# A Perceiver layer on one core: opening banks, the last key block in fours, MLP low parts one step later, expert chunks earlier, and unread products of ones on TensorE

## The chip, the cores and the metric

The kernel runs on one core of a Trainium2 chip. The metric is the time of one execution on the device, in microseconds (us). Names used below: PE is TensorE's matmul side and PEld its weight loads, DVE is VectorE, ACT is ScalarE, POOL is GpSimd, SP is SyncE, which here only issues transfers (DMAs).

## What is computed

A sequence `x` of 256 tokens with 512 features attends to a context of 25088 rows, then runs through a convolution with a linear recurrence and a gated MLP, and then through a causal attention whose three projections and output are mixtures of 16 experts. All is float32. Cut to what matters:

```python
x = x + xattn(layernorm(x), ctx, ctx)             # 16 heads of 32, softmax over 25088 keys, then w_o
y = rmsnorm(layernorm(x)) ; u = layernorm(x) + conv3(y) + scan(y)
x = x + u + (silu(n(u) @ w_gate + b_gate) * (n(u) @ w_up + b_up)) @ w_down + b_down   # n: rmsnorm, 2048 wide
z = layernorm(x) ; rw = softmax over the chosen of 16 experts of (normalized z @ sim - sigmoid(gates))
q, k, v = (sum over e of rw[e] * (z @ proj[e]) for proj in (q_proj, k_proj, v_proj))  # 16 x 64 wide
x = x + sum over e of rw[e] * (causal_attention(q, k, v) @ o_proj[e])
```

## The kernel before

Each engine has its own list of instructions, written out by hand and run in order; semaphores (`wait_ge`, `then_inc`) tie the lists together. Nothing plans or reorders the work. A large product is made of three products of rounded parts: each operand is split into a high part (ACT copies it into a rounded format) and a low part (DVE subtracts the high part from the whole); high by high, low by high and high by low are summed in PSUM, the eight-bank memory into which TensorE writes.

**Opening.** SP loads `x`, the weights and the first two context blocks of 512 rows. PE turns the normalized `x` (L582) and makes the queries (L596, result in banks 2 and 3, read by DVE in L1217, which signals `q_biased`). The list `STEPS` orders the rest on PE, ACT and DVE: K0, K1, K2, S0, K3, S1, S2, V0, S3, V1, M, V2, V3. K*n* and V*n* are four products each, of the first block's keys and values (`project`, L608 and L605; 12 matmuls of 512 columns each). ACT and DVE take a key product out of its bank (L1004, then L1227, which signals `kl_done`), DVE takes a value product out (L1234, `v_done`). S*n* (L621) scores a sample of the keys, whose maxima DVE reduces (L1253); M turns the maxima, and SP passes them on through two small transfers (L402, L404). The eight products use banks 7 and 6 in turn (`start_bank`), and each waits until the product two before it has been taken out of the bank.

**Main part.** 49 blocks of 512 keys. For each, PE interleaves scores (L635; 16 slots a block, two banks to a slot), the next block's value and key products, and the weighted sums (L647); ACT makes the exponentials (L997) and DVE sums them (L1242). `attend_block` in its branch `last` does the last block: scores of two slots, weighted sums of the two slots before, and in between products with `pick` (L682, `denominators`) that sum the exponentials over partitions. Eight such groups of four matmuls are made: four sum what DVE has added up, and one more for each of the last four slots, which DVE leaves out (`ADDED`).

**Middle.** `finish` inverts the denominators (L1286) and multiplies by `w_o` (L754, four channel groups `g` for two token halves `t`). DVE adds `x` (L1365), takes moments (L1359, L1361), ACT takes a root (L1098), DVE scales to `y0` and `z` (L1374), PE turns both (L797, L804), ACT copies them out of PSUM (L1103, L1112) and scales (L1107, L1109); DVE does the recurrence (L1381), the convolution (L1385, L1389) and two additions (L1394, L1398).

**MLP.** 16 steps `f` over the hidden width. PE makes gate and up of a step (L855, 24 matmuls of 256 columns) and, two steps behind, the product with `w_down` (L833, `down`, 6 matmuls of 512). DVE scales (L1420), ACT takes silu (L1124), DVE multiplies (L1424), ACT makes the high part of the hidden values (L1129), DVE the low part (L1429). In 11 of the 16 steps DVE then also makes the low part of a weight chunk (L1337, `lo_part`), and ACT its high part (L1084).

**Experts.** DVE takes moments again, PE turns `z3` (L871), makes the logits (L880) and six products with expert weights (L923). DVE works out the routing (L1471 to L1501), and for each product multiplies by the routing weights (L1513) and sums over experts (L1518). A small attention follows (L888 to L938), a transpose of its mixture (L944) and the output product (L955).

Of the kernel before, what the change touches and what calls it, by code (L numbers as in the profile page):

```python
# [27 lines left out]
P = 128  # L28
T = 256
# [33 lines left out]
ADDED = SLOTS * NB - KT  # L63
# [9 lines left out]

def start_bank(kind, n):

    return 7 - PRODUCTS.index((kind, n)) % 2
# [12 lines left out]
def perceiver_layer(nc, x_d, ctx_d, wq_d, wk_d, wv_d, wo_d, rows_d, small_d, wgate_d, wup_d, wdown_d, wproj_d, oproj_d,  # L89
                    out_d):  # L90
    with ExitStack() as es:
# [183 lines left out]
        class Run:  # L275
# [13 lines left out]
            def sums(self, b):  # L289
# [21 lines left out]
        (var_rooted, zT_copied, squared, msq_rooted, gate_done, z3T_copied, gated_exp, qkT_copied,  # L311
         escores_scaled, pr_ready, prT_copied) = (sem(n) for n in (
             "var_rooted", "zT_copied", "squared", "msq_rooted", "gate_done", "z3T_copied", "gated_exp",
# [3 lines left out]
        taps_made, yT_copied, y_scaled, scanned, left_added, right_added, state_added = (sem(n) for n in (  # L317
            "taps_made", "yT_copied", "y_scaled", "scanned", "left_added", "right_added", "state_added"))
# [46 lines left out]
        def _(sp):  # L365
# [76 lines left out]
            with general_path(sp):  # L442
# [17 lines left out]
                move(again)  # L460

# [105 lines left out]
        def _(pe):  # L567

            def open_sums(zeros):

                for bank in (4, 5):
                    mm = pe.matmul(ps[:, bank, :], zeros[:, 0, 0:P], zeros[:, 0:2, :].rearrange("p h q -> p (h q)"),
                                   start=True, stop=True)
                return mm

            pe.wait_ge(pad_set, 1)
            open_sums(q_pad)
            pe.wait_ge(ident_set, 2)
# [33 lines left out]
            def sample_scores(g):  # L612
# [39 lines left out]
            def begin(r):  # L652

                pe.wait_ge(ctx_lo_done, CT * (r.past + 1))
                for kind, n in STEPS:
# [6 lines left out]
                    if kind in "KV":  # L662
                        i = PRODUCTS.index((kind, n))
                        if i >= 2:
                            before, m = PRODUCTS[i - 2]
                            pe.wait_ge(kl_done if before == "K" else v_done, 4 * r.past + m + 1)
                        if (kind, n) == ("V", 0) and r is first_run:
# [23 lines left out]
            def attend(r):  # L691

                def attend_block(b, first, last, load):
                    if last:
# [4 lines left out]
                        for k in range(PAIRS):  # L699
                            for s in (2 * k + 2, 2 * k + 3):  # L700
                                if s < SLOTS:
                                    scores(r, b, s)
                            for s in (2 * k, 2 * k + 1):
                                weighted_sum(r, b, s)
                                if s // KT == G - 1:
                                    for j in range(HG):
                                        mm = denominators(G - 1, j, probs(s)[:, j, :])
                            if k == 0:
                                pe.wait_ge(summed, r.sums(b))
                                sum_denominators(G - 1, True)  # L710
                            elif k in (3, 5, 7):
                                g = (k - 3) // 2
                                pe.wait_ge(summed, r.sums(b) + KT * (g + 1))
                                mm = sum_denominators(g)
                        mm.then_inc(dens_made, 1)
# [19 lines left out]
            def finish(r):  # L735
# [13 lines left out]
                for g in range(G):  # L749
                    pe.wait_ge(attn_normed, G * r.before + g + 1)  # L750
                    for t in range(QT):
                        if r is first_run and g == 0 and t == 1:
                            pe.wait_ge(flag_ready, 1)
                        mm = pe.matmul(ps[:, 6 + t, :], attnT[:, g, t * P:(t + 1) * P], wo_sb[:, g, :], start=(g == 0),  # L754
                                       stop=(g == G - 1))
                        if g == G - 1:
                            mm.then_inc(projected, 1)
# [35 lines left out]

            for t in range(QT):
# [7 lines left out]
            for t in range(QT):  # L802
                for c in range(CT):
                    mm = pe.transpose(ps[:, c // 2, (c % 2) * T + t * P:(c % 2) * T + (t + 1) * P],  # L804
                                      z[:, t, c * P:(c + 1) * P], ident[:, :])
# [778 lines left out]
```

## Time and profile before

| | |
|---|---|
| median of 3 runs (lowest to highest) | 2044.21 us (2042.7 to 2044.54) |
| the profiled execution, its own time | 2044.4 us |
| its span, first to last instruction | 2042.7 us |
| PE, PEld, DVE, ACT busy | 98%, 78%, 72%, 53% |
| share of PE in the chain that ended last | 92% |
| mean granted clock of TensorE | 0.992 |

The chain that ended last is followed back from the last instruction, at each step to what released it. The granted clock is the share of TensorE's full 2.4 GHz that it was given; 0.50 is its lower level, 1.2 GHz.

### The profile page before, as it was taken

The page shows a single profiled execution, that of the slowest core. Times are in us where ns is not written, and L with a number is a line of the kernel's source. Part 1 is how long each engine was busy: PE and PEld are TensorE (multiplying, and loading weights), DVE is VectorE, ACT ScalarE, POOL GpSimd, SP SyncE. Part 2 cuts the span into 40 slices and gives each one's busy share as a digit, 9 for nine tenths or more (in the row PEclk, how much of TensorE's full clock was granted, in tenths as well). Part 3 has the DMA queues.
Part 4 walks back from the last instruction along what each step waited for, and adds up shares of the span by engine and source line. Part 5 has one row for each costly group of instructions (what it writes and reads, how often), then busy time and mean ns, then how long its engine had stood idle before and what let it go on. Part 6 is the DMA issues. An engine that isn't in the chain of part 4 may idle for free.

```text
span 2042.7 us, 40597 instructions
## 1 busy us (share of the span) xinstructions
PE 1993.7 (98%) x15073; PEld 1585.6 (78%) x15073; DVE 1472.2 (72%) x1572; ACT 1073.5 (53%) x1279; POOL 18.8 (1%) x23
## 2 busy tenths in 40 slices
PE   8999999999999999999999999999999999996987
PEld 6877787778777877787778777877877787774876
DVE  5777777777777777777777777777777777767676
ACT  3555555555555555555555555555555555546451
POOL 1000000000000000000000000000000000001000
PEclk9999999999999999999999999999999999998999
DMA  6444445445444454454444544544445445438220
GB/s 205 123 114 118 100 112 133 101 102 125 113 116 100 113 133 99 100 130 113 112 103 113 130 99 101 132 113 110 106 113 127 100 102 134 111 73 293 83 83 11
DMA packets 112807, 234.79 MB, mean 115 GB/s; under 512 B 20129, under 2 KB 21889, under 8 KB 106497
## 3 DMA queue, kind: packets, MB, share of 16 engines
q1 hardware_dynamic: 112770, 234.32, 46.1%
q8 instruction: 21, 0.34, 0.1%
q14 instruction: 16, 0.13, 0.0%
HBM read 77.95 MB, written 0.54 MB: 38 GB/s over the span
## 4 chain that ended last, share of the span: by engine, by line
PE 92%; DVE 5%; ACT 2%; DMA 1%; issue 1%; SPq 0%; DVEq 0%; ACTq 0%
PE ps L605 26%; PE ps L608 26%; PE ps L635 19%; PE ps L647 17%; DMA arena<-in_wv 1%; PE ps L923 1%; PE ps L955 1%; DVE wgate_r L1337 1%; DVE wdown L1518 0%; DVE wdown_r L1337 0%; DVE wup_r L1337 0%; DVE x_sb L1420 0%; ACT x_sb L1124 0%; DVE arena L1424 0%; DMA wgate<-in_wgate 0%
## 5 line engine op out<-in xcount | busy, mean ns | idle before, releaser
L1242 DVE TENSOR_TENSOR arena<-arena 128x1024 f32<-128x1024 f32 x392 | 480.3, 1225 | 387.8 <-ACT arena L997 367.0
L997 ACT ACTIVATE arena<-ps 128x1024 f32<-128x1024 f32 x392 | 380.9, 1024 | 468.8 <-PE ps L635 388.0
L1242 DVE TENSOR_TENSOR arena<-arena,probs_high 128x1024 f32<-128x1024 f32 x388 | 475.1, 1225 | 56.6 <-ACT probs_high L997 32.1
L635 PEld LDWEIGHTS ps<-q_stack,k_stack 97*128 97x128 f32 x3136 | 421.2, 190 | 67.1 <-issue 40.3
L635 PE MATMUL ps<-q_stack,k_stack 97*128 97x256 f32 x3136 | 449.9, 286 | 1.6 <-ACT arena L997 0.8
L997 ACT ACTIVATE probs_high<-ps 128x1024 f32<-128x1024 f32 x392 | 380.0, 1025 | 115.9 <-DVE arena L1242 79.0
L608 PE MATMUL ps<-ctx_high,w_split 128*128 128x512 f32 x1568 | 394.0, 393 | 2.6 <-DVE k_split L1227 2.6
L605 PE MATMUL ps<-w_split,ctx_high 128*128 128x512 f32 x1568 | 392.8, 392 | 0.0
L608 PEld LDWEIGHTS ps<-ctx_high,w_split 128*128 128x128 f32 x1568 | 282.6, 189 | 53.7 <-DVE k_split L1227 3.0
L605 PEld LDWEIGHTS ps<-w_split,ctx_high 128*128 128x128 f32 x1568 | 281.7, 189 | 50.6
L1004 ACT ACTIVATE k_split<-ps,small 128x512 fp32r<-128x512 f32 x196 | 135.0, 689 | 244.2 <-PE ps L608 244.2
L608 PE MATMUL ps<-staging_r,w_split 128*128 128x512 f32 x784 | 210.1, 390 | 0.0
L605 PE MATMUL ps<-w_split,staging_r 128*128 128x512 f32 x784 | 209.6, 389 | 0.0
L647 PE MATMUL ps<-arena 128*32 128x256 f32 x3136 | 189.9, 382 | 0.0
L647 PE MATMUL ps<-probs_high,arena 128*32 128x256 f32 x3136 | 188.0, 379 | 0.0
L1227 DVE SCALAR_TENSOR_TENSOR k_split<-ps,small,k_split 128x512 fp32r<-128x512 f32 x196 | 146.9, 750 | 46.4 <-ACT k_split L1004 46.4
L608 PEld LDWEIGHTS ps<-staging_r,w_split 128*128 128x128 f32 x784 | 147.7, 188 | 30.8
L605 PEld LDWEIGHTS ps<-w_split,staging_r 128*128 128x128 f32 x784 | 147.1, 188 | 30.6
L647 PEld LDWEIGHTS ps<-arena 128*32 128x32 f32 x3136 | 91.7, 109 | 84.5 <-issue 33.8
L647 PEld LDWEIGHTS ps<-probs_high,arena 128*32 128x32 f32 x3136 | 101.6, 110 | 67.2
L1234 DVE TENSOR_TENSOR arena<-ps,rows 128x512 f32<-128x512 f32 x196 | 134.0, 684 | 5.6 <-PE ps L605 5.6
L1269 DVE TENSOR_TENSOR staging_r<-staging,ctx_high 128x512 fp32r<-128x512 f32 x188 | 128.1, 681 | 0.0
(222 smaller groups left out, 736.7 us busy)
## 6 DMA issues: line engine op xcount, KB each, us to landing
k_stack<-k_split SPq DMA_DIRECT2D x1176, 128.0 KB, 2.5
staging<-in_ctx SPq DMA_DIRECT2D x49, 1024.0 KB, 5.5
wup<-in_wup SPq DMA_DIRECT2D x2, 2048.0 KB, 12.6
wup<-in_wproj SPq DMA_DIRECT2D x2, 2048.0 KB, 10.8
wgate<-in_wgate SPq DMA_DIRECT2D x1, 3072.0 KB, 15.9
wdown<-in_wdown SPq DMA_DIRECT2D x1, 3072.0 KB, 24.3
wgate<-in_wproj SPq DMA_DIRECT2D x1, 2048.0 KB, 8.9
oproj<-in_oproj SPq DMA_DIRECT2D x1, 2048.0 KB, 13.5
```

The lines of the kernel that those rows point to most:

```text
L605: mm = pe.matmul(ps[:, bank, :], context(b, s)[:, c, n * P:(n + 1) * P], w_sb[:, 2 + w, c, :], start=(i == 0), stop=(i == len(terms) - 1))
L608: mm = pe.matmul(ps[:, bank, :], w_sb[:, w, c, n * P:(n + 1) * P], context(b, s)[:, c, :], start=(i == 0), stop=(i == len(terms) - 1))
L635: mm = pe.matmul(ps[:, 2 * (s % 2) + j // 2, (j % 2) * T:(j % 2 + 1) * T], stk[0:STACK, HG * g + j, kt * P:(kt + 1) * P], q_stk[0:STACK, H ...
L647: mm = pe.matmul(ps[j * DH:(j + 1) * DH, 4 + g // 2, (g % 2) * T:(g % 2 + 1) * T], v_sb[:, b[1], kt, (HG * g + j) * DH:(HG * g + j + 1) * DH],
L923: mm = pe.matmul(ps[:, PROJ_BANK[i] + half, :], z_part[:, c, t * P:(t + 1) * P], w_part[:, c, :], start=(n == 0 and c == 0), stop=(n == 2 ...
L955: mm = pe.matmul(ps[:, 2 + t, :], m[:, e, t * P:(t + 1) * P], w[:, e, :], start=(i == 0 and e == 0), stop=(i == 2 and e == ET - 1))
L997: act.activation(probs(s), ps[:, 2 * (s % 2):2 * (s % 2) + 2, :], ACT.Exp, scale=SCALE).then_inc(exp_done, 1)
L1004: act.activation(k_sb[:, 0, g, :], ps[:, bank, :], ACT.Identity, bias=par("b_k")[:, g:g + 1]).then_inc(kh_done, 1)
L1227: v.scalar_tensor_tensor(k_sb[:, 1, g, :], ps[:, bank, :], par("b_k")[:, g:g + 1], k_sb[:, 0, g, :].bitcast(F32), ALU.add, ALU.subtract).t ...
L1234: v.tensor_tensor(v_sb[:, b[1], kt, :], ps[:, bank, :], rows[:, 0, :], ALU.add).then_inc(v_done, 1)
L1242: v.tensor_tensor(acc[:, HG * g:HG * (g + 1), :], acc[:, HG * g:HG * (g + 1), :], probs(s), ALU.add).then_inc(summed, 1)
L1269: v.tensor_tensor(context(b, 1)[:, c], staging[:, b[1], c], context(b, 0)[:, c].bitcast(F32), ALU.subtract).then_inc(ctx_lo_done, 1)
```

## The change

**Opening.** The eight products use three banks by a table, and `left_by` names the product whose bank one takes over. K2 goes to bank 3 and waits for the query bias in place of K0's low key part; S1, which writes to that bank, waits for K2's. ACT makes one exponential of a constant after the maxima.

**Last block.** Scores and weighted sums go in groups of four slots. DVE sums 14 slots instead of 12, so two groups of matmuls with `pick` fall away.

**Middle.** `w_o` goes by token half, and the moments of the first half are taken before the second half's addition. ACT takes the root ahead of the high part of the first gate chunk. `z` is turned by plain products with the identity, into banks 0 to 3, and PE adds the recurrence's state there with four more products; one ACT copy and four DVE additions go.

**MLP and experts.** The low part of the hidden values is made one step later, while silu runs (`h_low`). Two pieces of DVE work on `x1` and the first expert chunks move to other steps. The moments of `x2` go by half. The third expert weight's two high parts (ACT) and two low parts (DVE) are made ahead of the routing instead of after it.

**Products of ones.** `idle_products` multiplies a 128x128 tile of ones by itself into a bank that nobody reads: 18 and 5 in the opening, 20 before `y0` is turned, 24 after the state products, 24 and 8 around the turning of `z3`, 10 and 12 around the small attention's last product.

```diff
+START_BANKS = [7, 6, 3, 7, 6, 7, 6, 7]
-    return 7 - PRODUCTS.index((kind, n)) % 2
+    return START_BANKS[PRODUCTS.index((kind, n))]
+def left_by(kind, n):
+    i = PRODUCTS.index((kind, n))
+    same = [m for m in range(i) if START_BANKS[m] == START_BANKS[i]]
+    return PRODUCTS[same[-1]] if same else None
...
+            def idle_products(n, bank):
+                for _ in range(n):
+                    pe.matmul(ps[:, bank, 0:P], ones[:, :], ones[:, :], start=True, stop=True)
...
+            pe.wait_ge(ones_set, 1)
+            idle_products(18, 7)
             pe.wait_ge(pad_set, 1)
             open_sums(q_pad)
+            idle_products(5, 7)
...
+                if g == 1:
+                    pe.wait_ge(kl_done, 3)
...
+                        elif n == 2:
+                            pe.wait_ge(q_biased, 1)
...
-                        for k in range(PAIRS):
-                            for s in (2 * k + 2, 2 * k + 3):
+                        for g in range(G):
+                            for s in range(KT * g + 2, KT * g + 6):
                                 if s < SLOTS:
                                     scores(r, b, s)
-                            for s in (2 * k, 2 * k + 1):
+                            if g > 0:
+                                pe.wait_ge(summed, r.sums(b) + KT * g)
+                                sum_denominators(g - 1, g == 1)
+                            for s in range(KT * g, KT * (g + 1)):
                                 weighted_sum(r, b, s)
...
+                for t in range(QT):
+                    if r is first_run and t == 1:
+                        pe.wait_ge(flag_ready, 1)
+                    for g in range(G):
...
+            idle_products(20, 5)
             for t in range(QT):
                 pe.wait_ge(y0_ready, t + 1)
...
+            for c in range(CT):
+                pe.wait_ge(scanned, c + 1)
+                pe.matmul(ps[:, c, 0:T], ident[:, :], state[:, c, :], start=False, stop=True, skip_group_check=True
+                          ).then_inc(z_turned, 1)
+            idle_products(24, 5)
...
+            root(scales[:, :, :], var_ready, var_rooted, 2)
             gate_hi_part(0)
-            root(scales[:, :, :], var_ready, var_rooted, 2)
...
+                v.wait_ge(z_turned, c + 1)
+                v.tensor_tensor(xinT[:, c, :], ps[:, c, 0:T], conv[:, c, :], ALU.add).then_inc(xin_ready, 1)
...
+                if f >= 1:
+                    h_low(f - 1)
                 v.wait_ge(gate_done, f + 1)
...
             expert_lo(1, 1)
+            expert_lo(2, 0)
+            expert_lo(2, 1)
...
-                    if i < 2:
-                        expert_lo(2, i)
-                    elif i < 4:
+                    if i in (2, 3):
                         oproj_lo_part(i - 2)
```

How the instructions stand on the two engines that matter, at three places. A row is line, operation, output tile, input tiles, shape and count; `ps` is PSUM; the changed kernel's line numbers are its own.

PE, start of the last block, before (`q_stack`: scores, `arena`: weighted sums, `pick`: denominators):

```order
L635 MATMUL ps<-q_stack,k_stack 128x256 x16
L647 MATMUL ps<-arena 32x256 x8
L682 MATMUL ps<-arena,pick 32x256 x4
L635 MATMUL ps<-q_stack,k_stack 128x256 x8
L647 MATMUL ps<-arena 32x256 x8
```

The same place in the change:

```order
L656 MATMUL ps<-q_stack,k_stack 128x256 x24
L668 MATMUL ps<-arena 32x256 x16
L656 MATMUL ps<-q_stack,k_stack 128x256 x16
L706 MATMUL ps<-arena,pick 32x256 x4
L668 MATMUL ps<-probs_high,arena 32x256 x16
```

Six slots are scored before the first weighted sum instead of four, and four slots at a time instead of two.

DVE, first step of the MLP and the start of the second, before (`x_sb`: scaling, `arena`: product with silu, `arena_r`: low part of the hidden values, `wdown_r`: low part of a weight chunk):

```order
L1420 TENSOR_TENSOR x_sb<-ps,arena 128x512
L1424 SCALAR_TENSOR_TENSOR arena<-x_sb,small 128x256
L1429 TENSOR_TENSOR arena_r<-arena,arena_r 128x256
L1337 TENSOR_TENSOR wdown_r<-wdown,staging_r 128x2048
L1420 TENSOR_TENSOR x_sb<-ps,arena 128x512
```

The same in the change:

```order
L1440 TENSOR_TENSOR x_sb<-ps,arena 128x512
L1446 SCALAR_TENSOR_TENSOR arena<-x_sb,small 128x256
L1367 TENSOR_TENSOR wdown_r<-wdown,staging_r 128x2048
L1440 TENSOR_TENSOR x_sb<-ps,arena 128x512
L1433 TENSOR_TENSOR arena_r<-arena,arena_r 128x256
L1446 SCALAR_TENSOR_TENSOR arena<-x_sb,small 128x256
```

The first step's low part now stands behind the weight chunk and behind the second step's scaling.

PE, from the product with `w_o` to the first gate product, before:

```order
L754 MATMUL ps<-staging,early 128x512 x8
L766 UNCONDITIONAL_BRANCH
L797 MATMUL ps<-ident,early 128x128 x8
L804 MATMUL ps<-ident,arena 128x128 x8
L855 MATMUL ps<-early_r,gate_hi 128x256 x4
```

The same in the change (`ones`: the unread products; L830: the state products):

```order
L776 MATMUL ps<-staging,early 128x512 x8
L787 UNCONDITIONAL_BRANCH
L583 MATMUL ps<-ones 128x128 x20
L819 MATMUL ps<-ident,early 128x128 x8
L826 MATMUL ps<-ident,arena 128x128 x8
L830 MATMUL ps<-early,ident 128x256 x4
L583 MATMUL ps<-ones 128x128 x24
L882 MATMUL ps<-early_r,gate_hi 128x256 x4
```

The products of ones stand in PE's list ahead of the transposes and of the gate product, which can't start before they are through.

## Rows read from the trace of the kernel before

**Rows 1.** Busy time in three stretches: length; per engine busy us (instructions); granted clock; DMA.

```profile
51.13:1836.79 1785.66, 1785.66 (x13825) 1415.84 (x13825) 1303.89 (x1347) 966.33 (x1149) 0.00 (x0) 1.00 0.47 112
1836.79:1858.77 21.98, 21.09 (x256) 13.68 (x256) 14.70 (x13) 17.23 (x18) 0.71 (x1) 1.00 0.83 274
1887.69:1893.04 5.35, 5.35 (x25) 5.35 (x26) 0.79 (x3) 1.17 (x4) 0.00 (x0) 0.53 0.05 15
```

**Rows 2.** The chain that ended last, opening: start us, length us, engine, line, count.

```profile
22.16 1.23 DVE arena L1217
28.27 4.61 PE ps L608 x12
32.87 0.84 PE ps L621 x8
59.75 2.75 PE ps L605 x12
66.20 3.59 PE ps L647 x64
```

**Rows 3.** PE in time order: start, length, line, operation, shapes, records [idle before, releaser].

```profile
10.70 9.48 PE L596 MATMUL ps<-arena 128*128 128x256 f32 x32
...
51.13 1.21 PE L635 MATMUL ps<-q_stack,k_stack 97*128 97x256 f32 x8 [0.78 <-DVE arena L1234]
...
1862.45 7.13 PE L754 MATMUL ps<-staging,early 128*128 128x512 f32 x16
1874.97 1.97 PE L797 MATMUL ps<-ident,early 128*128 128x128 f32 x8 [5.38 <-DVE early L1374]
...
1897.48 1.03 PE L819 MATMUL ps<-ident,staging 128*128 128x128 f32 x8
...
1945.48 0.64 PE L855 MATMUL ps<-early_r,gate_hi 128*128 128x256 f32 x4
...
1948.35 0.40 PE L833 MATMUL ps<-staging_r,arena_r 128*128 128x512 f32 x1
```

**Rows 4.** DVE in time order: opening, then the middle.

```profile
16.96 2.49 DVE L1207 TENSOR_TENSOR staging_r<-staging,ctx_high 128x512 fp32r<-128x512 f32 x4
...
1870.42 1.43 DVE L1359 BATCH_NORM_STATS2 stats<-early 128x6 f32<-128x512 f32 x2
...
1884.14 1.42 DVE L1394 TENSOR_TENSOR early<-early 128x256 f32<-128x256 f32 x4
```

**Rows 5.** SP in time order, opening: transfers issued.

```profile
34.07 7.64 SPq L394 DMA_DIRECT2D k_stack<-k_split  x12
...
46.62 0.28 SPq L404 DMA_DIRECT2D q_stack<-max_dram  x1
```

**Rows 6.** ACT in time order, two slots of the last block.

```profile
1842.36 1.94 ACT L997 ACTIVATE probs_high<-ps 128x1024 f32<-128x1024 f32 x2 [1.07 <-PE ps L635]
```

**Rows 7.** The chain that ended last, from the last block on.

```profile
1841.23 0.43 PE ps L682 x8
...
1870.69 1.91 ACT gate_hi L1084
1872.62 1.28 ACT L1098
...
1887.69 5.36 PE ps L855 x24
...
1897.50 0.70 DVE x_sb L1420
...
1900.17 2.20 DVE wdown_r L1337
...
1967.61 0.70 DVE early L1443
...
1974.96 7.19 PE ps L923 x24
...
2027.72 11.73 PE ps L955 x48
```

More of the change, by code:

```diff
@@ L62 @@
 PAIRS = SLOTS // 2
-ADDED = SLOTS * NB - KT
+ADDED = SLOTS * NB - 2
 DENS = 7
@@ L1016, in begin @@
                                        scale=-1.0).then_inc(max_negated, 1)
+                act.activation(fewcol[:, 7, 0:1], ones[:, 0:1], ACT.Exp)
                 act.wait_ge(q_stacked, 16 * STACK_DMAS)
@@ L1151, in _ @@
             act.activation(z3T, ps[:, 2:4, :], ACT.Copy).then_inc(z3T_copied, 1)
+            for half in range(2):
+                hi_part("wv_e", chunk(wproj_hi[2], half), chunk(wproj[2], half))
             act.wait_ge(shifted, 1)
             act.activation(route[:, 5], route[:, 4], ACT.Exp).then_inc(gated_exp, 1)
-            for half in range(2):
-                hi_part("wv_e", chunk(wproj_hi[2], half), chunk(wproj[2], half))
             hi_part("oproj", oproj_hi, oproj[:, :, :])
@@ L1272, in sum_block @@
                 def sum_block(b, first, last, load):
-                    for s in range(SLOTS - KT if last else SLOTS):
+                    for s in range(SLOTS - 2 if last else SLOTS):
                         sum_exps(r, b, s, first)
@@ L1354, in oproj_lo_part @@
                 lo_part("oproj", oproj_lo[:, part, :], oproj[:, part, :], oproj_hi[:, part, :], 1)
-            def moments(src):
-                for t in range(QT):
-                    chained(v.bn_stats(stats[:, t, :], src[:, t, :]))
-                for t in range(QT):
-                    chained(v.bn_aggr(mv[:, t, :], stats[:, t, :]))
             for t in range(QT):
@@ L1408, in _, with h_low @@
             v.wait_ge(rinv_ready, 1)
-            for f in range(FT):
-                if f == 2:
-                    v.wait_ge(sum_turned, 1)
-                    for t in range(QT):
-                        chained(v.tensor_tensor(x1[:, t, :], x1[:, t, :], ps[:, 2 + t, :], ALU.add))
-                if f == 4:
-                    for t in range(QT):
-                        chained(v.tensor_tensor(x1[:, t, :], x1[:, t, :], rows[:, 1, :], ALU.add))
+            def h_low(f):
+                v.wait_ge(h_hi_done, f + 1)
+                if f >= H_RING:
+                    v.wait_ge(down_used, f - H_RING + 1)
+                v.tensor_tensor(h_lo[:, f % H_RING, :], hT[:, f % H_RING, :], h_hi[:, f % H_RING, :].bitcast(F32),
+                                ALU.subtract).then_inc(h_lo_done, 1)
+            for f in range(FT):
                 v.wait_ge(gate_made, f + 1)
@@ L1438, in _ @@
                     down_lo(f // CF + 1 if f == 2 else f // CF)
-                if f in (FT - 3, FT - 1):
-                    expert_lo(0, (f - FT + 3) // 2)
+                if f == 3:
+                    v.wait_ge(sum_turned, 1)
+                    for t in range(QT):
+                        chained(v.tensor_tensor(x1[:, t, :], x1[:, t, :], ps[:, 2 + t, :], ALU.add))
+                if f == CF + 3:
+                    for t in range(QT):
+                        chained(v.tensor_tensor(x1[:, t, :], x1[:, t, :], rows[:, 1, :], ALU.add))
+                if f in (FT - 3, FT - 2):
+                    expert_lo(0, f - FT + 3)
+            h_low(FT - 1)
             for t in range(QT):
```

82 lines of the change are left out of this document (33 added, 49 removed).

## The prediction

> **What bounds the kernel now.** I read the busy time by stretch first. From the first scores to the last block PE is busy in all of 1785.66 us [rows 1]: 48 blocks of 37.2 us that no part of the change touches, so I cost the main part at nothing. That leaves 51.1 us ahead of it and 206 us behind it, where an edit is worth what it takes off the chain of waits. There I read the chain [rows 2, 7] and then each engine in time order [rows 3 to 6]. The reader is to see two kinds of loss. One is waiting: PE stands idle until DVE or ACT has made something. The other is TensorE's clock: behind a long idle stretch it is at its lower level, as in the first gate product, whose 24 matmuls took 5.36 us at a granted clock of 0.53 [rows 1, 7], while the same 24 matmuls in a later step took 1948.35 - 1945.48 = 2.87 us [rows 3]. The sum below is made against the profiled execution, 2044.4 us, which is 0.2 us over the median shown.
>
> **Price of a product of ones.** No row shows a 128x128 by 128-column product. A float32 product leaves two records (L754: 8 products, 16 records). 512 columns cost 7.13/16 = 0.446 us a record [rows 3], so 128 columns a quarter, 0.11; eight transposes of 128 columns at the full clock cost 1.03/8 = 0.13 with their drain [rows 3]. Two records: 0.22 to 0.26 us, and I take 0.22, since these products follow each other without a drain. At the lower clock the transposes cost 1.97/8 = 0.25 a record [rows 3], 0.49 a product. There is a rule against the change: the Trainium skill ("TensorE: Matmul & The Clock Gate", Part 3, "The mechanism") says that a weight load overlaps matmuls in flight only when its row group differs, and all these products use all rows. Its load time (columns over 1.2 GHz, same page) would then add 0.11 us to each record, 98 products in the tail would cost some 21 us more, and by that estimate the time would be 2043 us. The trace disagrees: the transposes also load 128 columns for each 128 that they move, and took 0.13 in all.
>
> **Opening, -5.1.** Before, the chain has a hole ahead of K2, which waits for K0's low key part and then runs 4.61 us instead of 2.75 [rows 2], because the clock has fallen. Three banks remove that wait: K2 now needs the query bias, done at 22.16 + 1.23 = 23.4 [rows 2]. K0 can start when the context's low parts are done, 16.96 + 2.49 = 19.45 [rows 4]. PE now ends the query product at 20.2 [rows 3]; with the clock raised earlier by 23 products of ones its 32 records of 256 columns cost about 32 x 0.223 = 7.1 instead of 9.48, so it ends near 18.5 even if the products delay it by 1 us. From 19.5, PE has eight products at 2.75, four samples at 0.84 and the turn of the maxima (0.1): 25.5 us, to 45.0; then V3 must be taken out, as before (the 0.78 idle ahead of the first scores, rows 3): 45.9. I find no hole left: K2 would start at 25.0, behind the bias; K3 at 28.6, just behind K0's low part, done when K2 starts today (28.27); S1 at 31.4, where K2's low part, two ACT and DVE turns behind, should be done near 30.5. On SP, the stacking of the first keys still ends at 34.07 + 7.64 = 41.7 [rows 5]; the two transfers of the maxima come behind it and should land near 45.5, just in time. First scores at 46.0 instead of 51.13. The bounds: -5.5 if hand-overs are shorter; -3.2 if the clock falls in the pause between 18.5 and 19.5 and K0 costs 1.9 more, as K2 did. The early exponential only moves a table load into idle time.
>
> **Last block, +0.8.** Two groups with `pick` go: 2 x 0.43 = 0.86 [rows 7]. But a slot's scores take two of four banks, so the third and fourth of a group must wait for the exponentials of the first two. A slot is about 0.6 (1.21/2, rows 3), an exponential 0.97 (1.94/2, rows 6). In a group of four, the first two scores end at 1.15; the third waits until about 1.8, the fourth until 2.75, and ends at 3.3; denominators 0.43, four weighted sums 3.59/2 = 1.8 [rows 2]: 5.5 us, in which PE stands idle for 1. Slots 0 to 5 take 5.1 (four exponentials in a row), their sums 1.8, two full groups 11, and the last group, with only two slots to score and three lots of denominators behind, 4.8: 22.7 against 21.98 [rows 1]. What hid the exponentials was the weighted sums between every two slots. Bounds: -0.9 (nothing but the saving), +1.5.
>
> **Middle, -5.3.** By token half, the first half's moments hide behind the second half of `w_o` (half of 7.13): half of 1.43 and of two aggregations, 0.9 [rows 4]. With the root ahead of the gate chunk, its table load of 1.28 [rows 7], which ACT does before it waits (it follows the copy without a pause), falls into the wait: `y0` comes 2.2 us earlier, near 1872.8. But 20 products started at 1869.6 (1862.45 + 7.13) end at 1874.0, so PE takes up `y0` 1.2 late, and turns it in 1.03 instead of 1.97 [rows 3]: -2.0. DVE then loses one of its four-part additions, 1.42 [rows 4], of which the chain gains 1.3; the state products run under the convolution on DVE. So the gate product could start 3.3 earlier, at 1884.4; 24 products behind the last state product (near 1879.6) end at 1884.9: -2.8. At the full clock it gains 5.36 - 2.87 = 2.5: -5.3 at the first scaling, 1892.2 instead of 1897.50 [rows 7]. Bounds: -5.8 (no overshoot), -4.
>
> **MLP, -6.4.** Today the loop runs from 1897.50 to 1967.61, 70.1 us [rows 7], and in the chain scaling, silu, product, high part, low part and a weight chunk's 2.20 follow each other in most steps: 2.67 from 1897.50 to 1900.17, and 2.20, 4.9 a step. With the low part under silu, DVE's step falls to about 1.8 + 2.2 = 4.0, and PE's own step is more: 2.87 for the gate and 6 x 0.229 = 1.38 (2.75/12, rows 2) for `down`, 4.25. So PE becomes the bound. The first `down` waits for the low part, which is now late: 1.8 + 2.2 + 0.7 + 0.4 = 5.1 behind the first scaling. Behind it stand 16 `down` and 13 gate products, 59.4; the first half of the result is ready 0.7 before the end. 63.8 instead of 70.1, about -6.4 with the chunk that no longer stands ahead of the addition. Bounds: -6.5, -3 (DVE still sets the pace in half of the steps).
>
> **To the expert products, +1.0.** The moments by half and the full-clock transposes gain about 2 here, but 24 products (5.3) end 1.6 behind `z3`, and 8 more (1.76) end 0.5 behind its high part. From `x2` to the first expert product 8.3 instead of 1974.96 - 1967.61 = 7.35 [rows 7]. Bounds: 0, +1.6.
>
> **Experts, -7.3.** The first product's 24 matmuls cost 24 x 0.229 = 5.5 instead of 7.19 [rows 7]: -1.7; but the two low parts moved ahead of the logits (2 x 2.20) hold DVE 0.7 longer: -1.0. They no longer stand between the first two sums over experts: -4.4, since DVE alone is the bound there. At the end the transposes of the mixture and the start of the output product run at the full clock (-0.9 and 11.73 - 48 x 0.229 = -0.8), the hand-over by half gains the other transposes' 0.6, and 12 products overshoot by 0.4: -1.9. Bounds: -8, -4.5.
>
> Sum: -5.1 + 0.8 - 5.3 - 6.4 + 1.0 - 7.3 = -22.3, 2044.4 - 22.3 = 2022.1 us.
>
> **The rivals.** (1) The products of ones don't raise or hold the clock: they run at 0.49 us and stand in PE's list ahead of work that is ready. 98 of them in the tail are 98 x 0.27 = 26 us longer than in my sum, and the full-clock gains (2.5 + 1.7 + 0.9 + 0.9 + 0.8 = 6.8) go: 2055 us, slower. For it: the 20 start 1 us before data is there, and stretches that idle today lie between. Against: behind the gate product and the sum of squares, plain products both, the transposes of 1897 ran at the full clock [rows 3]. It decides from 0.22 + 22.3/98 = 0.45 us a product; a load standing ahead of each record even at the full clock (about 0.11 for each, 0.44 a product) would give 2043.7, no change, and is what the rule above comes to. (2) The DVE and ACT chain still paces the MLP, because a wait of one step replaces the other: -3 instead of -6.4, 2025.5. Against it: 4.0 is under 4.25, though by little. (3) The clock falls ahead of K0, or a bank wait is left in the opening: 2024. For it: PE does pause there. (4) The products cost 0.22 but the clock falls in spite of them, so that gate, expert and output products start cold: 2022.1 + 6 = 2028.
>
> **How the numbers follow.** Chances: my sum as it stands 0.60; rival 2 0.14; rival 3 0.14; rival 4 0.07; rival 1 0.05, of which 0.01 for the loads with no change. All good bounds together are 2017.7 (-26.7); the poor ones (-11.6) give 2032.8; since they won't all meet I take 2018.5 to 2030, which holds all but rival 1 and chains of mishaps. About 0.2% (4.1 us) is what a measurement of this kernel can tell from no change. All cases but rival 1 are faster by more: 0.95 faster, 0.01 the same, 0.04 slower.
>
> **What would show it.** In the profile after: first scores near 46 and a K2 of 2.75; the last block near 22.7, with pauses of PE ahead of each third and fourth slot; products of ones at 0.22; a first gate product of 2.9; MLP steps of 4.25 without PE idle; weighted sums over experts 3.2 apart for the first two. I would be wrong if a product of ones costs 0.3 or more, or if the MLP loop stays over 66 us.

## The result and the profile after

The changed kernel took 2034.0 us (median of 6 runs, 2033.59 to 2035.58) against 2044.08 us (6 runs, 2041.82 to 2046.42) for the kernel before on the same chip: a ratio of 0.9948, 95% interval 0.9939 to 0.9958. It is 10.1 us faster, more than the 4.1 us that the prediction counted as no change, but 12 us short of the forecast 2022.1 and 4 us above the range. The profiled execution took 2034.29 us with a span of 2032.5 (2042.7 before).

By stages, each read between the same two instructions in both traces, the differences add up to the measured -10.2 us of span.

| stage | from, to (after) | forecast | measured |
|---|---|---|---|
| opening | start, first scores 46.83 | -5.1 | -4.3 |
| main part | 46.83, 1832.40 | 0 | -0.1 |
| last block | 1832.40, inversion of the sums at 1857.53 | +0.8 | +3.1 |
| middle | 1857.53, first scaling 1898.54 | -5.3 | +2.3 |
| MLP | 1898.54, `x2` 1962.94 | -6.4 | -5.7 |
| to the experts | 1962.94, first expert product 1971.37 | +1.0 | +1.1 |
| experts | 1971.37, span's end | -7.3 | -6.6 |

The middle alone accounts for 7.6 of the 12 us, the last block for 2.3. ("The inverted sums" below is the start of that inversion on DVE.) The windows that answer to [rows 1] are the main part, the last block and the first gate product (columns as there):

```profile
46.83:1832.40 1785.57, 1785.57 (x13824) 1416.78 (x13824) 1304.29 (x1345) 965.04 (x1148) 0.00 (x0) 1.00 0.47 112
1832.40:1857.53 25.13, 22.24 (x244) 14.09 (x240) 17.15 (x14) 17.08 (x17) 0.27 (x1) 0.93 0.80 267
1890.94:1893.91 2.97, 2.97 (x28) 2.97 (x26) 0.19 (x1) 0.58 (x2) 0.00 (x0) 1.00 0.02 6
```

The main part is the same. The gate product has the full clock, as forecast. The last block, though it has two groups of `pick` less, is longer, and its mean granted clock is 0.93 instead of 1.00.

The chain that ended last, from the end of the output projection on (start, length, what; it answers to [rows 7]; L583 is the product of ones, L819 the transposes of `y0`, L882 gate and up, L860 `down`, L1440 the scaling, L1367 low parts of weights, L1541 the product with routing weights):

```profile
1868.35 1.61 issue
1869.96 1.72 PE ps L583 x13
1871.68 3.79 issue
1875.46 4.59 PE ps L583 x27
1880.06 0.89 PE ps L819 x8
...
1891.19 2.89 PE ps L882 x24
...
1898.54 0.70 DVE x_sb L1440
...
1903.57 1.61 PE ps L860 x6
1905.18 2.87 PE ps L882 x24
...
1963.59 5.36 PE ps L583 x48
...
1975.11 4.50 DVE wup_r L1367 x2
...
1986.54 1.24 DVE wdown L1541
...
1989.79 1.14 DVE wdown L1541
```

The first five rows are the miss. The forecast had the 20 products run from 1869.6 to 1874.0 in one piece. They stood in two pieces with 1.61 and 3.79 us of "issue" ahead of them, time in which PE waited for nothing that the profile shows, and ended at 1880.1. `y0` had been ready since 1871.86. The second piece is slow besides: its 27 records took 4.59 us, where 40 took 4.73 in e1 below, as the clock had fallen in the pause. The window of the second piece (columns as in [rows 1]):

```profile
1875.50:1880.10 4.60, 4.60 (x29) 4.60 (x29) 0.00 (x0) 0.00 (x0) 0.00 (x0) 0.68 1.01 405
```

Below these rows the chain is as forecast: gate products 2.87, `down` 1.39, 4.26 a step with no DVE or ACT row between; the first sums over experts 3.2 apart.

What PE did in that time is in the rows of the line that reads the flag and jumps over the general path (L368; queue of the engine, operation, ns min/median/max, start):

```profile
L368 DVEq COMPARE_BRANCH  x1: 63/63/63, 1863.0 to 1863.0; - x1
...
L368 PEldq COMPARE_BRANCH  x1: 6197/6197/6197, 1863.7 to 1863.7; - x1
```

PE's branch took 6.20 us, from 1863.7 to 1869.9, where the products begin. In the kernel before it took 6.41 and ended at 1871.1, inside the 5.38 us in which PE waited for `y0` anyway [rows 3]. The 20 products are the first work that stands behind the jump and is ready at once. The rows of [rows 3] list the engine's work alone; the branch stands among its queue's own rows, and the prediction didn't reckon with it.

What the branch waited for shows among the transfers. Queue q8 of the profile carries instructions, in packets of 16 KB. One of its packets begins at 1867.4, inside the branch, one at 1873.1, inside the 3.79 us, and none between them (queue, packets, MB, share; from 1866 to 1868 and again from 1872 to 1874):

```profile
q8 instruction: 1, 0.02, 2.9%
```

The profile doesn't say whose queue q8 is; that it is PE's is read from these times.

### The profile page after: what moved, and what is told of

It reads as the page before. It is cut to its first block, busy times and chain, and to the rows that moved or that the text cites. A ratio compares the mean times of both kernels' runs of the same rounds, so it can differ in the third digit from the quotient of the medians.

```text
span 2032.5 us, 41080 instructions
## 1 busy us (share of the span) xinstructions
PE 2011.1 (99%) x15315; PEld 1607.8 (79%) x15315; DVE 1473.5 (72%) x1570; ACT 1072.6 (53%) x1279; POOL 18.8 (1%) x23
## 4 chain that ended last, share of the span: by engine, by line
PE 96%; DVE 2%; ACT 1%; issue 1%; DMA 1%; SPq 0%; POOLq 0%; ACTq 0%; DVEq 0%
PE ps L627 26%; PE ps L624 26%; PE ps L656 19%; PE ps L668 17%; PE ps L882 2%; PE ps L860 1%; PE ps L583 1%; PE ps L986 1%; DMA arena<-in_wk 1%; DVE wdown L1546 0%; PE ps L776 0%; DVE wdown L1541 0%; DVE wup_r L1367 0%; PE ps L642 0%; ACT arena L1028 0%
```

## The experiments

Times are medians, with the runs' range, the ratio to the kernel before and its 95% interval; the kernel before stood at 2044.59 (e1 to e4), 2043.97 (e5 to e8) and 2044.65 (e9 to e12), so medians of different groups compare to within about 1 us. Products of ones are never read, so taking them out leaves no part of the computation out.

**e1: the same instructions, at other addresses.** The wait is the last line of the body that is jumped over.

```diff
                 pe.wait_ge(up_lo_again, 2)
+                idle_products(12, 5)
             idle_products(20, 5)
```

> The changed kernel with 12 more products of ones (48 instructions) inside the body of the general path, which is jumped over: nothing more is executed, but what stands behind the jump lies 48 instructions further on in PE's program. Theory F (fetch): PE stood idle for 1.61 and again 3.79 us behind that jump because its instructions had not arrived, and the second hole came 27 instructions behind the jump because a portion of the program ends there. Moved on by 48, that end no longer comes so soon: the 3.79 us hole goes, the 20 products run in one piece from about 1870 to 1875, the transposes of y0 begin near 1875 instead of 1879.9, and the time is about 5 us less, 2029. The branch itself still takes about 6.2 us. Rival P (price): the products are held up by what they themselves do (their count, the clock, a full queue); then a shift of addresses changes nothing: 2034, with the hole at the same place.

2031.09 us (2028.46 to 2031.89, 5 runs; 0.9931, 0.9917 to 0.9944). PE in time order (start, length, line, operation, shapes, records, idle before):

```profile
1869.71 4.73 PE L583 MATMUL ps<-ones 128*128 128x128 f32 x40 [1.42 <-issue]
1874.28 1.04 PE L820 MATMUL ps<-ident,early 128*128 128x128 f32 x8
```

The 3.79 us hole is gone, the products keep the full clock, and the transposes begin at 1874.28, near the 1875 of theory F. From the inverted sums to the gate product this execution is 5.6 us shorter, the hole and what the lower clock cost behind it. The median gains only 2.9: two of the five runs lie at 2028.5 to 2028.7, three at 2031.1 to 2031.9, and the profile is one of the two. Where the other three lose 2.6 us isn't seen.

**e2: without the 20 products.**

```diff
-            idle_products(20, 5)
             for t in range(QT):
                 pe.wait_ge(y0_ready, t + 1)
```

> The changed kernel without the 20 products of ones ahead of the transposes of y0; where the jump leads is unchanged. Theory F: the branch still ends near 1869.9, before y0 is there (1871.9); the 27 instructions that have arrived hold the 8 transposes of y0 (16 instructions), which so begin near 1871.9 instead of 1879.9, though at the lower clock (1.97 instead of 1.04 us); the transposes of z lose what is left of the hole, until about 1875.5, of which little is on the path, since the state products wait for the scan. About 7 us less: 2027. Rival P: 20 products at 0.22 are 4.4 us of plain work, less 1 us for a cold start: 2030.5.

2028.07 us (2026.16 to 2028.89; 0.9916, 0.9903 to 0.993), 5.9 less than the changed kernel.

```profile
1872.46 1.97 PE L818 MATMUL ps<-ident,early 128*128 128x128 f32 x8 [3.10 <-DVE early L1397]
1874.23 1.27 PE L825 MATMUL ps<-ident,arena 128*128 128x128 f32 x5
1876.47 1.39 PE L825 MATMUL ps<-ident,arena 128*128 128x128 f32 x11 [0.97 <-issue]
```

The transposes of `y0` now wait for DVE alone. The hole has moved into the transposes of `z`: behind 13 matmuls and 14 weight loads (8 and 6, PEld), 27 instructions. The changed kernel stopped behind 13 and 14 as well (first the loads of e2 ahead of its hole, then the changed kernel):

```profile
1874.02 1.40 PEld L825 LDWEIGHTS ps<-ident,arena 128*128 128x128 f32 x6
```

```profile
1869.96 1.64 PEld L583 LDWEIGHTS ps<-ones 128*128 128x128 f32 x14 [2.44 <-issue]
1869.96 1.72 PE L583 MATMUL ps<-ones 128*128 128x128 f32 x13 [1.61 <-issue]
```

It goes by the place in the program, not by the kind of work.

**e3: the products ahead of the jump.**

```diff
             finish(first_run)
+            idle_products(10, 5)
             with general_path(pe):
...
-            idle_products(20, 5)
```

> The changed kernel with 10 products of ones ahead of the jump (behind the output projection) in place of the 20 behind it. Theory F: PE's sequencer runs ahead of the array, so the branch is still reached near 1864 and its 6.2 us pass under the output projection and the products; the products run from 1868.4 to 1870.6, and the transposes of y0 begin at the full clock when y0 is there, near 1871.9: about 8 us less, 2026. The jump's target has moved on by 40 instructions, so there is no second hole either. Rival P: the branch waits until all the products ahead of it are done and is only then followed; y0 is taken up near 1877, 3 us less: 2031.

2030.62 us (2030.48 to 2032.79; 0.9935, 0.9921 to 0.9948). PE in time order, and the branch:

```profile
1867.37 2.39 PE L583 MATMUL ps<-ones 128*128 128x128 f32 x20
1874.99 1.97 PE L819 MATMUL ps<-ident,early 128*128 128x128 f32 x8 [5.23 <-issue]
```

```profile
L368 PEldq COMPARE_BRANCH  x1: 6457/6457/6457, 1868.5 to 1868.5; - x1
```

My own expectation failed, and the time is the rival's (2031): with 40 more instructions ahead of it the branch began at 1868.5 instead of 1863.7, 1.3 us before the products ended, and nearly all of its 6.46 us came behind them. In the changed kernel much of the branch is hidden because the sequencer gets to it 4.6 us before the output projection ends. From the inverted sums on, e3 is 3.0 us shorter than the changed kernel.

**e4: the last block in pairs again, the saved denominators kept.**

```diff
-                        for g in range(G):
-                            for s in range(KT * g + 2, KT * g + 6):
+                        for k in range(PAIRS):
+                            for s in (2 * k + 2, 2 * k + 3):
                                 if s < SLOTS:
                                     scores(r, b, s)
-                            if g > 0:
-                                pe.wait_ge(summed, r.sums(b) + KT * g)
-                                sum_denominators(g - 1, g == 1)
-                            for s in range(KT * g, KT * (g + 1)):
+                            for s in (2 * k, 2 * k + 1):
                                 weighted_sum(r, b, s)
+                            if k in (3, 5, 7):
+                                g = (k - 3) // 2
+                                pe.wait_ge(summed, r.sums(b) + KT * (g + 1))
+                                sum_denominators(g, g == 0)
```

> The changed kernel with the last block's slots in pairs again (two scores, two weighted sums), but with the saving kept (one round of denominators from sums for 14 of 16 slots); the jump's target is at the same place, so only the last block differs. Theory L: in fours PE waits for exponentials between the scores and loses the full clock for the first weighted sums (3.45 us instead of 1.9); pairs give back both: the block takes 22.0 - 0.9 = 21.1 us instead of 25.1, 4 us less: 2030. Rival: the exponentials on ACT or the sums on DVE pace the block in either order, and pairs give 1 us or nothing: 2033 to 2034.

2031.2 us (2030.93 to 2033.27; 0.9933, 0.9919 to 0.9946), 2.8 less than the changed kernel. The changed kernel's first group (PE in time order), and the window of its first weighted sums:

```profile
1834.26 0.74 PE L656 MATMUL ps<-q_stack,k_stack 97*128 97x256 f32 x4 [0.64 <-ACT arena L1028]
...
1837.03 0.84 PE L656 MATMUL ps<-q_stack,k_stack 97*128 97x256 f32 x4 [0.17 <-ACT arena L1028]
1837.80 3.45 PE L668 MATMUL ps<-arena 128*32 128x256 f32 x32
```

```profile
1837.80:1841.20 3.40, 3.40 (x34) 1.41 (x33) 3.09 (x4) 1.13 (x2) 0.00 (x0) 0.54 0.49 104
```

The same of e4, and the window of its whole block:

```profile
1836.33 0.74 PE L656 MATMUL ps<-q_stack,k_stack 97*128 97x256 f32 x4 [0.64 <-ACT arena L1029]
1837.24 0.74 PE L656 MATMUL ps<-q_stack,k_stack 97*128 97x256 f32 x4 [0.18 <-ACT arena L1029]
1837.92 1.07 PE L668 MATMUL ps<-arena 128*32 128x256 f32 x16
```

```profile
1834.47:1855.96 21.49, 20.52 (x244) 13.13 (x240) 17.16 (x14) 17.23 (x17) 0.57 (x1) 1.00 0.90 293
```

The block takes 21.5 instead of 25.1 us. In fours PE scores four slots in a row in short pieces, 0.64, 0.18, 0.20 and 0.17 us of idle ahead of them, and the 32 weighted sums behind run at a granted clock of 0.54, the lower level: 3.45 us against 1.91 in the later groups. That is 1.5 of the 3.6 us; the waits of 0.82 in each of the two later full groups and the two extra waits of the first are the other 2.0. The waits are in every trace with groups of four, the lower clock isn't: e1, e2 and e8 have it (2.86 to 3.27 us for the 32 weighted sums), e3 and e6 don't, with the same four waits. There the block takes 23.5 us. e6:

```profile
1838.10 1.93 PE L666 MATMUL ps<-arena 128*32 128x256 f32 x32
```

So pairs give 2.0 us in either case, and 1.6 more where the clock falls in fours. None of the eight traces with pairs shows such a fall in this block.

**e5: e1, e4 and 8 products behind the jump instead of 20.**

```diff
-            idle_products(20, 5)
+            idle_products(8, 5)
```

> The changed kernel with three edits: 12 products in the body of the general path that is jumped over (as in e1), 8 products of ones behind the jump instead of 20, and the last block in pairs with the saving kept (as in e4). Theory F and L together: the branch ends near 1870 (at the changed kernel's times), 8 products fill PE until y0 is there at 1871.9, the transposes of y0 and of z run at the full clock with no hole, and the first gate product begins 8 us earlier; the last block gives 3 to 3.5 more: 2034.0 - 8 - 3.3 = 2022.7. Rival: the two gains overlap, since another chain (the context's last transfers, VectorE) then sets the time: 2026.

2022.8 us (2021.25 to 2023.09, 4 runs; 0.9894, 0.9879 to 0.9909). Both causes add up, as expected: in its trace the last block is 3.6 us shorter than in the changed kernel, and the way from the inverted sums to the gate product 7.8 us (25.66 against 33.41). That it also comes close to the first forecast is luck, as it is another kernel.

```profile
1866.24 2.05 PE L583 MATMUL ps<-ones 128*128 128x128 f32 x16 [1.34 <-issue]
1868.13 1.04 PE L821 MATMUL ps<-ident,early 128*128 128x128 f32 x8
```

**e6: no product of ones.** All eight calls of `idle_products` are taken out, 23 products put into the body that is jumped over.

> The changed kernel without any product of ones (in the opening, ahead of y0, ahead of the gate products, of z3, of the expert products, of the attended values, of the output product); the target of the jump is kept where it was, by 23 products in the body that is jumped over. To be compared with e2, which has all but the 20 (2028.1). Theory C (clock): without them PE falls to its lower clock in each pause: about 1.5 us in the opening, 2.4 at the first gate product, 0.5 at the expert products (the colder products less what the fill overshot) and 1.3 at the end: 2033.8. Rival: the regrouping alone brings the gain, and the products only fill time that is waited out anyway: 2028.

2027.73 us (2027.06 to 2029.55; 0.9922, 0.9908 to 0.9935), as e2. By the medians the products bring nothing, but the traces don't agree with that: from the inverted sums on, e6 takes 3.6 us longer (171.4 against 167.8), and ahead of them it is shorter by 2.2, of which 1.6 is the last block, where its clock held (e4). e9 to e11 were made to part the two.

**e7: one part alone, in the kernel before.**

```diff
+            for _ in range(20):
+                pe.matmul(ps[:, 5, 0:P], ones[:, :], ones[:, :], start=True, stop=True)
             for t in range(QT):
                 pe.wait_ge(y0_ready, t + 1)
```

> The kernel before with nothing changed but 20 products of ones behind the jump, ahead of the transposes of y0. Theory F: the branch ends near 1871.1; the end of the portion lies 29 instructions further than in the changed kernel, at 56, so about 14 products run, then PE stands idle until near 1876.5, and the last 6 end near 1877.7, 3.3 us behind y0 (1874.4), of which the full clock gives 0.9 back: 2.4 us slower than before. Rival P: no hole; the products end near 1875.5, 1.1 behind y0, and give 0.9 back: no change.

2046.33 us (2045.19 to 2048.58, 11 runs; 1.0012, 1.0003 to 1.0021): 2.4 slower, as theory F gave.

```profile
1870.20 3.39 PE L795 MATMUL ps<-ones 128*128 128x128 f32 x28 [1.62 <-issue]
1876.28 1.60 PE L795 MATMUL ps<-ones 128*128 128x128 f32 x12 [2.69 <-issue]
```

The hole comes after 28 matmuls and their loads, 56 instructions, 29 later than in the changed kernel. Counted in the two programs, the jump's target lies 29 instructions earlier here, so the end of the portion of the program is the same place.

**e8: no large transfers while PE jumps.** The loop issues the loads of the gate and down weights.

```diff
+            sp.wait_ge(y_turned, 1)
             for rest, (a, z) in enumerate(((0, 1), (1, CHUNKS))):
```

> The changed kernel in which SP issues the loads of the gate and down weights only when the transposes of y0 are done, so that no large transfer runs while PE waits for its instructions. It is slower by about 10 us, since those weights come later; what is to be read is PE's branch (6.20 us in the changed kernel) and the hole behind it (3.79 us). Theory T (transfers in the way): with the queue empty the branch takes 2 to 3 us and the second hole shrinks below 2. Rival: the fetch takes its time whatever else the transfers do: 6 us and near 3.8 again.

One run, 2035.97 us. The branch, PE, and a window of 3 us in the branch (the last two columns are the transfer engines' busy share and GB/s):

```profile
L368 PEldq COMPARE_BRANCH  x1: 3697/3697/3697, 1862.7 to 1862.7; - x1
```

```profile
1867.14 1.61 PE L584 MATMUL ps<-ones 128*128 128x128 f32 x13
1869.96 3.17 PE L584 MATMUL ps<-ones 128*128 128x128 f32 x27 [1.21 <-issue]
```

```profile
1864.00:1867.00 3.00, 3.00 (x8) 1.33 (x7) 1.57 (x3) 1.28 (x1) 1.99 (x3) 1.00 0.02 5
```

Between the theories, nearer to T: with the transfer engines idle (0.02) the branch takes 3.70 instead of 6.20 us, the hole 1.21 instead of 3.79. From the branch's end (1866.4) to the second piece are 3.6 us again, 5.6 in the changed kernel (1869.9 to 1875.46): about as long as the branch itself in either kernel, as if the second arrival were asked for only when the first was there. The packets on q8 say the same: in the 13 executions with the loads in the way the first begins 3.5 to 4.0 us after the branch does, here at 1863.6, 0.9 us after it, and the second at 1867.1. So most of the branch is the time until the fetch begins. The weights that came late cost less than I had expected: 2 us, not 10.

**e9, e10, e11: what the products are worth.** e9 is e5 with fewer of them (in this order ahead of the gate products, ahead of and behind the transposes of `z3`, and twice ahead of the output product); e10 is e9 without the opening's 23, and e11 without any, both with the jump's target kept in place.

```diff
-            idle_products(24, 5)
+            idle_products(20, 5)
-            idle_products(24, 5)
+            idle_products(17, 5)
-            idle_products(8, 5)
+            idle_products(5, 5)
-            idle_products(10, 5)
+            idle_products(9, 5)
-            idle_products(12, 5)
+            idle_products(9, 5)
```

> The kernel of e5 (2022.8) with the unread products cut to what the waits hold by the traces of e2 and e6: 20 instead of 24 ahead of the gate products, 17 instead of 24 ahead of the transposes of z3, 5 instead of 8 behind them, 9 instead of 10 and of 12 at the end. Theory: the 24 ended 1.5 us behind z3 (from x2 to the transposes 5.84 us with, 4.33 without), the 8 ended 0.6 late, the 24 ahead of the gate 0.9, the last 12 0.4: 3.4 us less, 2019.4. Rival: the expert stage is paced by VectorE, and an earlier first expert product only waits there: 1 us less, 2021.8.

> As e9, without the 18 and 5 products of the opening (the jump's target kept in place). Theory: the first scores wait for the transfer of the maxima behind the context's stacked keys, not for TensorE; the query product is 2.9 us slower but the first scores come at 47.2 (e6) against 46.8 to 47.9 with the products: no change against e9, 2019.4. Rival, the prediction's: the products bring about 1.5 us in the opening, which is then lost: 2021.

> As e10, without the products of the tail too, so that no product of ones is left; the jump's target kept in place. Theory C (clock): by the traces of e6 and e2 the tail's products gain 1.5 us at the first gate product, 2.0 in the experts' stage and 1.0 ahead of the output product, once they don't overshoot, and the turned y0 and z are 0.9 each at the lower clock: 5 us slower than e10, 2024.5. Rival, by the equal medians of e6 and e2 (2027.7 and 2028.1): the tail's products gain nothing: within 1 us of e10.

e9: 2021.06 us (2020.52 to 2021.56, 4 runs; 0.9884, 0.9869 to 0.99). 1.7 less than e5, between the two expectations, though the two kernels' ranges overlap; with e10 the fastest kernel here. e10: 2021.37 (2020.95 to 2022.54, 4 runs; 0.9889, 0.9874 to 0.9904): the opening's products are worth nothing that can be measured. e11: 2025.49 (2024.58 to 2027.15, 4 runs; 0.9905, 0.989 to 0.9921): the tail's are worth 4.1 us once they don't overshoot. e10 and e11 reach the inverted sums at the same 1853.4, so their tails can be laid side by side. Two of the rows of the first gate product, of e10 and then of e11:

```profile
1878.67 0.74 PE L882 MATMUL ps<-early_r,gate_hi 128*128 128x256 f32 x4
1879.24 0.64 PE L882 MATMUL ps<-early_r,wgate_r 128*128 128x256 f32 x4
```

```profile
1878.88 1.22 PE L880 MATMUL ps<-early_r,gate_hi 128*128 128x256 f32 x4 [4.51 <-ACT early_r L1141]
1879.90 1.05 PE L880 MATMUL ps<-early_r,wgate_r 128*128 128x256 f32 x4
```

The products move the start by nothing and hold the clock: behind 4.51 us of idle the same matmuls take 1.05 instead of 0.64. The first scaling comes 2.9 us later without them (1889.2 against 1886.3). In e6 and e2 this gain was there too, but e2's overshoot (1.7 by e9) and e6's shorter way to the inverted sums stood against it: first scores 0.7 us earlier, and a last block of 23.5 us instead of 25.1, since its clock didn't fall in that execution.

**e12: the opening's banks alone, in the kernel before.** `START_BANKS`, `left_by` and the two waits that go with them; no products, no early exponential.

> The kernel before with the opening's three banks and their waits alone; no product of ones, no early exponential, all else as before. Theory: K2 no longer waits for K0's low key part and the clock doesn't fall, which is the whole gain of the opening: first scores at 47 instead of 51.1, 4 us less: 2040. Rival: without the products PE starts cold and about 1.5 of it is lost: 2041.5.

2040.05 us (2039.17 to 2042.39, 11 runs; 0.9983, 0.9974 to 0.9992): 4.6 less than before, the whole gain of the opening.

```profile
10.78 8.88 PE L606 MATMUL ps<-arena 128*128 128x256 f32 x32
...
24.95 1.98 PE L618 MATMUL ps<-ctx_high,w_split 128*128 128x512 f32 x8
...
46.12 1.22 PE L647 MATMUL ps<-q_stack,k_stack 97*128 97x256 f32 x8 [0.78 <-DVE arena L1249]
```

The query product is slow (8.88) and K2 is at the full clock all the same (two thirds of it in 1.98; [rows 2] had 4.61 for the whole). The first scores are no later than in the changed kernel.

## Why the prediction was wrong, step by step

- **Middle: the step that failed.** "20 products started at 1869.6 end at 1874.0, so PE takes up `y0` 1.2 late." The price was right at the full clock (0.22; the later 24 took 5.27), the start, the single piece and the clock were not: PE's next instructions weren't there for 1.61 and 3.79 us, and behind the second hole the products ran at the lower clock, some 1.5 us longer, so that the 20 took 0.32 each. The forecast put PE's branch, 6.20 us, at nothing. e1 removes the second hole by addresses alone, e7 makes both in the kernel before, e8 shortens both by emptying the transfer engines, and e2 and e5 give the time back. So this is shown. The rest of the step held: from the inverted sums to the scaling that makes `y0` it took 13.33 us instead of 15.6, and the gate product 2.97. The Trainium skill ("Runtime: NRT & Kernel Launch", "Instruction fetch mechanics") says that the program comes in blocks of 16 KiB that the sequencer fetches itself while it executes, and that a taken branch to a block that isn't there must wait for a fetch. The trace agrees: the page of the profile counts 23 packets with 0.38 MB on one instruction queue, 16.5 KB each, and one begins inside the branch. The same section of the Trainium skill calls the crossing of a block's end mostly hidden; just behind a jump it wasn't here, 3.79 us.
- **Last block: the direction was right and the size was not**, +3.1 for +0.8. Pauses ahead of the third and fourth slot came as forecast, and a full group took 5.74 where 5.5 was said. The first group was the miss: the clock fell in it (0.54), 1.5 us, and its six slots of scores took 5.4 where the forecast had 5.1. The sum had no term for the clock here. e4 shows that pairs give 3.6 back. The fall varies between executions, for no cause seen here: in e3 and e6 the clock held, and their blocks of 23.5 us are 1.5 longer than before, at the forecast's upper bound.
- **Opening: nearly**, -4.3 for -5.1. The steps came as named: K0 at 19.68 (19.5 said), K2 at 25.22 (25.0) with no fall of the clock, S1 at 31.61 (31.4), first scores 46.83 (46.0). But the reason was half wrong: the products of ones, to which it gave the faster query product, add nothing (e10, e12); K0 waits for the context either way. Rows of the changed kernel's PE, and of SP ([rows 5] had the maxima's transfer at 46.62):

```profile
10.57 7.17 PE L615 MATMUL ps<-arena 128*128 128x256 f32 x32 [0.31 <-ACT arena L999]
19.68 2.07 PE L627 MATMUL ps<-ctx_high,w_split 128*128 128x512 f32 x8 [1.94 <-DVE staging_r L1237]
```

```profile
44.60 0.28 SPq L414 DMA_DIRECT2D q_stack<-max_dram  x1
```

- **MLP**, -5.7 for -6.4: PE became the bound at 4.26 a step (4.25 said); the first `down` came late, as said. **To the experts**, +1.1 for +1.0. **Experts**, -6.6 for -7.3: up to the first product with routing weights 0.8 (1.0 said), the moved low parts 4.3 (4.4), the part behind the sums 1.5 (1.9).
- **The rivals.** None of the four named the cause. Rival 1 was right that products in PE's list can stand ahead of ready work, but not by their price. Of the two signs of being wrong, the MLP loop's 66 us didn't come (64.4), and 0.3 a product came only behind the hole. The Trainium skill's rule that was weighed against the change ("TensorE: Matmul & The Clock Gate", Part 3, "The mechanism": weight loads that don't overlap) is not borne out: 0.22 a product was measured, 0.44 would have followed.

## What to carry to other kernels

Filling idle time is free only where the filler can start and end inside the wait. Read what the queues' own rows (branches, loads of registers) say about a stretch of "waiting" before putting work into it, since one wait can hide another. Behind a taken jump an engine's program has to be fetched; keep work that is ready away from there or, as e1 did, place the jump's target far from the end of a block, and cut fillers to the wait that the trace without them shows.

## What the runs showed of the hardware

- A taken jump over some 3400 instructions (counted in the program) held PE for 5.9 to 6.5 us in all runs with the transfer engines busy, and 3.7 with them idle. DVE, ACT and SP branch in 50 to 63 ns, but DVE's next work came late too: its first addition behind the jump began at 1866.62, 3.6 us after its branch and 1.7 us after the half of the output projection that it reads was done (1864.92), behind 3.89 us of idle for which the profile shows no releaser:

```profile
1866.62 0.69 DVE L1388 TENSOR_TENSOR early<-ps,x_sb 128x512 f32<-128x512 f32 x1 [3.89 <-issue]
```

- Code that is never executed changes the time: 48 instructions in a body that is jumped over took out a hole of 3.79 us.
- PE's sequencer doesn't run ahead without end: 40 more instructions in the queue delayed the branch by 4.8 us.
- Four pauses of 0.16 to 0.64 us between short pieces of scores were followed by the lower clock in four traces (0.54 in the changed kernel, 32 weighted sums in 3.45 us) and not in two (e3 and e6, 1.93); two such pauses, of 0.64 and 0.18, were not in any.
